# Softmax attention on one core: maxima transposed after their pass, one PSUM bank an image, mask on GpSimd, squares on ScalarE

### What does this kernel compute?

```python
q = q * cos + _rotate_half(q) * sin
k = k * cos + _rotate_half(k) * sin
k = jnp.repeat(k, NREP, axis=1)
v = jnp.repeat(v, NREP, axis=1)
scores = jnp.einsum('bhtd,bhsd->bhts', q, k) / jnp.sqrt(jnp.float32(HD))
causal = jnp.tril(jnp.ones((Tx, Tx), dtype=bool))
scores = jnp.where(causal[None, None], scores, jnp.float32(-1e+30))
att = jax.nn.softmax(scores, axis=-1)
y = jnp.einsum('bhts,bhsd->bhtd', att, v).transpose(0, 2, 1, 3).reshape(Bx, Tx, Cx)
x = x + y @ wo.T
flat = _rmsnorm(x, ln2_w).reshape(-1, Cx)
probs = jax.nn.softmax(flat @ router_w.T, axis=-1)
```

### What was edited?

The maxima of all images get a buffer of their own (`mx`, now cleared by GpSimd after `hz1` instead of at the start), and their transposes run in one go behind the pass into banks 0 to 3, copied by ScalarE a pair of images at a time; the next image's scores wait for the reductions alone, and the filler matmuls (`keep_busy`) inside the pass go. In the second pass the mask matmuls go; GpSimd zeroes the masked exponentials instead (`causal`), and `weigh` waits for it. Weighed values, sums and projection of one image share one bank, with four images in flight, and `project` runs three images back. ScalarE takes the squares and their sums for the first three pairs of images (`squares`), and VectorE's order behind the loop changes.

```diff
--- before.py
+++ after.py
@@ -40,7 +40,7 @@
 EARLY = 6
 FT = (0, 1, 2, 6)
 QK = (5, 0)
-FILLS = 13
+FILLS = 12
 
 
 ROOT = {}
@@ -92,7 +92,7 @@
             "z1", "zT_mm", "zT", "gv_mm", "v_sb", "zv_mm", "zv", "p_mm", "p_sb", "lo_mm", "hz1", "h1",
 
             "xn", "z2", "xT_mm", "xT", "v_mm", "vall", "qk_mm", "rope_cs", "keys", "s_mm", "nmax", "mT_mm", "mT",
-            "st_mm", "p_exp", "y_mm", "y_rec", "y_sb", "pr_mm", "x2",
+            "st_mm", "p_exp", "p_sel", "sq", "mx0", "y_mm", "y_rec", "y_sb", "pr_mm", "x2",
 
             "xr", "rT_mm", "rT", "lg_mm", "lg_max", "lg_exp", "wp3", "wT_mm", "wT", "up0_mm", "up_mm", "silu", "bw", "hh",
             "dn_mm", "ym", "ymT_mm", "h2",
@@ -153,7 +153,7 @@
         Vall = sb("Vall", [P, NT, NKV, 2 * HD])
 
         mT = sb("mT", [128, B, N])
-        mx = sb("mx", [P, 2, 2, 128])
+        mx = sb("mx", [P, B, 2, 128])
         SP_ = sb("SP_", [128, 2, 2, NH, 3 * P])
         mask = sb("mask", [P, P], BF16)
         PT = SP_[0:P, 0]
@@ -277,7 +277,7 @@
             fills = [(hid[D:D + 2, :], 1.0), (mhalf[:, :], -0.5), (GC[D:128, :], 0.0),
                      (TA[D:128, :], 0.0), (TA[D:D + 1, :], 1.0), (PB[D:128, :, :], 0.0), (TB[D:128, :], 0.0),
                      (TB[D:D + 1, :], 1.0), (ms[D:128, :], 0.0), (ms[D:D + 1, :], 1.0), (ones[:, :], 1.0),
-                     (Vall[:, :, :, :], 0.0), (mx[:, :, :, :], 0.0)]
+                     (Vall[:, :, :, :], 0.0)]
             for n, (ap, value) in enumerate(fills):
 
                 if n:
@@ -296,6 +296,7 @@
 
             pool.wait_ge(S["z1"], PAIRS)
             nc.gpsimd.tensor_tensor(HZ[:, :, :], H[:, :, :], Z[:, :, :], ALU.add).then_inc(S["hz1"], 1)
+            nc.gpsimd.memset(mx[:, :, :, :], 0.0).then_inc(S["mx0"], 1)
             for g in range(PAIRS):
                 inv_root("xn", g, r2)
             inv_root("z2", 0, rstd, NT)
@@ -305,7 +306,19 @@
                 nc.gpsimd.tensor_tensor(TB[:, g * CW:(g + 1) * CW], kcs[:, g % 2, 0, :], kcs[:, g % 2, 1, :], ALU.add
                                         ).then_inc(S["keys"], 1)
 
-            for g in range(PAIRS):
+            def causal(b):
+
+                pool.wait_ge(S["p_exp"], b + 1)
+                for k in range(2):
+                    block = PT[:, b % 2, :, 2 * k * P:(2 * k + 1) * P]
+                    last = nc.gpsimd.affine_select(block, block, [[0, NH], [1, P]], ALU.is_ge, 0.0, 0, -1)
+                last.then_inc(S["p_sel"], 1)
+
+            for b in range(B):
+                causal(b)
+                if b == 5:
+                    inv_root("xr", 0, r2)
+            for g in range(1, PAIRS):
                 inv_root("xr", g, r2)
             for name in ("z3", "z4", "y"):
                 for g in range(PAIRS):
@@ -353,14 +366,24 @@
             act.wait_ge(S["v_mm"], 1)
             nc.scalar.copy(Vall[:, :, :, 0:HD].rearrange("p t k e -> p (t k) e"), bank(4, P, NT * NKV, HD)).then_inc(S["vall"], 1)
 
-            for b in range(B):
-                act.wait_ge(S["mT_mm"], b + 1)
-                nc.scalar.copy(mT[:, b, :], ps[:, 4 * (b % 2), 3 * P:5 * P]).then_inc(S["mT"], 1)
+            for g in range(PAIRS):
+                act.wait_ge(S["mT_mm"], g + 1)
+                nc.scalar.copy(mT[:, 2 * g:2 * g + 2, :].rearrange("p b n -> p (b n)"), bank(g, 128, CW)).then_inc(S["mT"], 1)
+
+            def squares(g):
+                act.wait_ge(S["x2"], 2 * g + 2)
+                for t in range(4 * g, 4 * g + 4):
+                    last = nc.scalar.activation(Z[:, t, :], Y[:, t, :], ACT.Square, accum_out=r2[:, t:t + 1])
+                last.then_inc(S["sq"], 1)
+
             for b in range(B):
                 act.wait_ge(S["st_mm"], b + 1)
                 after(act, "y_mm", b - 1)
                 nc.scalar.activation(PT[:, b % 2, :, :], ps[0:P, 0:NH, 0:3 * P], ACT.Exp, scale=HD ** -0.5
                                      ).then_inc(S["p_exp"], 1)
+                if b in (4, 6):
+                    squares((b - 4) // 2)
+            squares(2)
 
             for g in range(PAIRS):
                 act.wait_ge(S["rT_mm"], g + 1)
@@ -587,20 +610,24 @@
                 last.then_inc(S["rope_cs"], 1)
 
             def head_columns(b, t):
-                return mx[:, b % 2, t, :].rearrange("p (h o) -> p h o", h=NH)[:, :, 0]
-
+                return mx[:, b, t, :].rearrange("p (h o) -> p h o", h=NH)[:, :, 0]
+
+            dve.wait_ge(S["mx0"], 1)
             for b in range(B):
                 dve.wait_ge(S["s_mm"], b + 1)
-                after(dve, "mT_mm", b - 1)
                 bk = 4 * (b % 2)
                 V_.tensor_reduce(head_columns(b, 0), ps[0:P, bk:bk + NH, 0:P], axis=X, op=ALU.max)
                 V_.tensor_reduce(head_columns(b, 1), ps[0:P, bk:bk + NH, P:3 * P], axis=X, op=ALU.max).then_inc(S["nmax"], 1)
 
+
             def mean_square(g):
                 t = slice(4 * g, 4 * g + 4)
-                dve.wait_ge(S["x2"], 2 * g + 2)
-                link(V_.tensor_tensor(Z[:, t, :], Y[:, t, :], Y[:, t, :], ALU.mult))
-                link(V_.tensor_reduce(r2[:, t], Z[:, t, :], axis=X, op=ALU.add))
+                if g == PAIRS - 1:
+                    dve.wait_ge(S["x2"], 2 * g + 2)
+                    link(V_.tensor_tensor(Z[:, t, :], Y[:, t, :], Y[:, t, :], ALU.mult))
+                    link(V_.tensor_reduce(r2[:, t], Z[:, t, :], axis=X, op=ALU.add))
+                else:
+                    dve.wait_ge(S["sq"], g + 1)
                 V_.tensor_scalar(r2[:, t], r2[:, t], 1.0 / D, 1e-6, ALU.mult, ALU.add).then_inc(S["var"], 1)
 
             def router_input(g):
@@ -612,34 +639,34 @@
 
 
             def normalise(b):
-                bk = 4 + 2 * (b % 2)
+                bk = 4 + b % 4
                 dve.wait_ge(S["y_mm"], b + 1)
-                V_.reciprocal(yrec[:, b % 2, :], ps[:, bk + 1, 0:N]).then_inc(S["y_rec"], 1)
+                V_.reciprocal(yrec[:, b % 2, :], ps[:, bk, N:2 * N]).then_inc(S["y_rec"], 1)
                 dve.wait_ge(S["y_rec"], b + 1)
+                after(dve, "pr_mm", b - 1)
                 V_.tensor_tensor(yT[:, b % 2, :], ps[:, bk, 0:N], yrec[:, b % 2, :], ALU.mult).then_inc(S["y_sb"], 1)
 
             def residual(b):
-                bk = 4 + 2 * (b % 2)
                 dve.wait_ge(S["pr_mm"], b + 1)
-                V_.tensor_tensor(Y[:, 2 * b:2 * b + 2, :], ps[0:P, bk, N:N + 2 * D].rearrange("p (t d) -> p t d", t=2),
+                V_.tensor_tensor(Y[:, 2 * b:2 * b + 2, :], ps[0:P, 4 + b % 4, 2 * N:2 * N + 2 * D].rearrange("p (t d) -> p t d", t=2),
                                  Z[:, 2 * b:2 * b + 2, :], ALU.add).then_inc(S["x2"], 1)
 
-            for b in range(B - 1):
-                if b:
-                    residual(b - 1)
+            for b in range(B):
+                if b > 1:
+                    residual(b - 2)
+                if b in (5, 7):
+                    mean_square((b - 5) // 2)
                 normalise(b)
-                if b in (3, 5):
-                    mean_square((b - 3) // 2)
-                if b in (4, 6):
-                    router_input((b - 4) // 2)
-            normalise(B - 1)
+                if b == 6:
+                    router_input(0)
             residual(B - 2)
+            router_input(1)
+            residual(B - 1)
             mean_square(2)
-            residual(B - 1)
             mean_square(3)
             router_input(2)
+            router_input(3)
             link(V_.tensor_tensor(H[:, :, :], H[:, :, :], Y[:, :, :], ALU.add))
-            router_input(3)
 
             dve.wait_ge(S["lg_mm"], 1)
             link(V_.tensor_reduce(sm[:, 0, :], bank(4, P, NT, NE), axis=X, op=ALU.max))
@@ -1039,9 +1066,7 @@
             def scores(b):
 
                 bk = 4 * (b % 2)
-                if b > 1:
-                    keep_busy(2, bk + 1)
-                after(pe, "mT", b - 1)
+                after(pe, "nmax", b - 1)
                 for t in range(2):
                     for h in range(NH):
                         rows, a = slice(32 * h, 32 * h + 32), (2 * b + t) * P
@@ -1055,18 +1080,21 @@
 
             def maxima_to_rows(b):
 
-                pe.wait_ge(S["nmax"], b + 1)
                 for t in range(2):
-                    last = nc.tensor.transpose(ps[:, 4 * (b % 2), (3 + t) * P:(4 + t) * P], mx[:, b % 2, t, :], ident[0:P, 0:P])
-                last.then_inc(S["mT_mm"], 1)
+                    last = nc.tensor.transpose(ps[:, b // 2, (2 * (b % 2) + t) * P:(2 * (b % 2) + t + 1) * P],
+                                               mx[:, b, t, :], ident[0:P, 0:P])
+                if b % 2:
+                    last.then_inc(S["mT_mm"], 1)
 
             keep_busy(9, 3)
             pe.wait_ge(S["keys"], PAIRS)
             pe.wait_ge(S["vall"], 1)
-            scores(0)
-            for b in range(1, B):
+            for b in range(B):
                 scores(b)
-                maxima_to_rows(b - 1)
+            pe.wait_ge(S["nmax"], B - 1)
```

(33 more changed lines are left out.)

### What did one profiled run look like?

How to read it: one execution, slowest core, us unless ns; L and a number is a source line. 1 busy time by engine, 2 the same in 40 slices (tenths; PEclk the granted TensorE clock), 3 DMA queues, 4 the chain that set the end, 5 groups by cost and what they waited for, 6 DMA issues and landing times.

```text
span 384.1 us, 7095 instructions
## 1 busy us (share of the span) xinstructions
PE 305.5 (80%) x2879; PEld 173.2 (45%) x2879; DVE 218.4 (57%) x692; ACT 150.0 (39%) x224; POOL 45.3 (12%) x51
## 2 busy tenths in 40 slices
PE   0727749897995879999999683989999999647991
PEld 0317636465774724333333360345555555413560
DVE  0074397672589274676669759123553637764456
ACT  1012100013331224123323311698888987458420
POOL 8234053200013000000002100000010101100012
PEclk9966758999997557999999966699999999888898
DMA  8997000000000000000000003000000000000001
GB/s 240 330 241 193 0 0 2 0 2 3 3 3 0 2 1 0 2 0 1 2 0 2 0 0 41 23 2 2 2 1 2 2 2 3 2 0 0 2 5 37
DMA packets 10257, 11.02 MB, mean 29 GB/s; under 512 B 8098, under 2 KB 8357, under 8 KB 9971
## 3 DMA queue, kind: packets, MB, share of 16 engines
q1 hardware_dynamic: 9072, 8.06, 8.7%
q10 hardware_dynamic: 819, 2.38, 1.8%
q0 software_dynamic: 336, 0.16, 0.3%
HBM read 10.06 MB, written 0.69 MB: 28 GB/s over the span
## 4 chain that ended last, share of the span: by engine, by line
PE 51%; DVE 23%; ACT 12%; issue 6%; POOL 5%; DMA 2%; POOLq 0%; SPq 0%; DVEq 0%; ACTq 0%
PE ps L223 48%; ACT SP_ L417 6%; DVE Z L513 3%; DVE yrec L617 2%; POOL rstd L292 2%; DVE up_sb L709 2%; ACT LQ_ L437 2%; DVE stat L497 1%; DMA qrows<-qp 1%; PE ps L1250 1%; DVE mv L503 1%; DVE up_sb L713 1%; ACT mT L411 1%; ACT up_sb L374 1%; DVE SP_ L584 1%
## 5 line engine op out<-in xcount | busy, mean ns | idle before, releaser
L417 ACT ACTIVATE SP_<-ps 128x1152 f32<-128x1152 f32 x64 | 68.8, 1131 | 19.0 <-PE ps L223 18.9
L223 PE MATMUL ps<-TA,w 64*128 64x384 f32 (+1 forms) x240 | 63.5, 627 | 8.1 <-ACT LQ_ L437 3.6
L292 POOL TENSOR_TENSOR rstd<-rstd,mhalf 96x4 f32<-96x4 f32 (+1 forms) x17 | 19.0, 1116 | 257.3 <-DVE rstd L508 257.3
L223 PE MATMUL ps<-RH,LQ_ 102*128 102x384 bf16 x192 | 40.7, 342 | 8.3 <-DMA LQ_<-qrows 6.7
L374 ACT ACTIVATE up_sb<-ps 128x384 f32<-128x384 f32 (+1 forms) x44 | 21.6, 492 | 56.9 <-PE ps L223 54.9
L223 PE MATMUL ps<-SP_,c 128*32 128x192 f32 x768 | 38.8, 336 | 1.4 <-DVE mT L776 0.6
L223 PEld LDWEIGHTS ps<-TA,w 64*128 64x128 f32 (+1 forms) x240 | 22.3, 217 | 29.0 <-issue 11.9
L223 PEld LDWEIGHTS ps<-SP_,c 128*32 128x32 f32 x768 | 22.9, 111 | 15.8 <-issue 10.9
L223 PEld LDWEIGHTS ps<-RH,LQ_ 102*128 102x128 bf16 x192 | 16.1, 101 | 28.8 <-issue 12.1
L709 DVE TENSOR_TENSOR up_sb<-up_sb,ps 128x384 f32<-128x384 f32 (+1 forms) x33 | 18.1, 550 | 13.7 <-ACT up_sb L374 13.4
L223 PE MATMUL ps<-up_sb,c 128*64 128x192 f32 (+1 forms) x176 | 24.0, 352 | 1.9 <-DVE up_sb L713 1.9
(11 more groups left out here) (233 smaller groups left out, 450.0 us busy)
## 6 DMA issues: line engine op xcount, KB each, us to landing
LQ_<-in_rep_dram SPq DMA_DIRECT2D x8, 576.0 KB, 20.1
w<-in_w_dram ACTq DMA_DIRECT2D x1, 1345.5 KB, 11.1
c<-in_c_dram SPq DMA_DIRECT2D x1, 1177.0 KB, 15.5
xP<-in_patches_dram SPq DMA_DIRECT2D x3, 256.0 KB, 4.1
xP<-in_patches_dram ACTq DMA_DIRECT2D x3, 256.0 KB, 6.9
out_dram<-Y SPq DMA_DIRECT2D x8, 48.0 KB, 1.6
qrows<-qp SPq DMA_DIRECT2D x2, 144.0 KB, 4.6
LQ_<-qrows SPq DMA_DIRECT2D x16, 18.0 KB
```

What stands on the lines that cost most here:

```text
L223: return nc.tensor.matmul(out_, lhsT, rhs, start=start, stop=stop, **k)
L292: nc.gpsimd.tensor_tensor(part, part, mhalf[:, 0:tiles], ALU.pow).then_inc(S["rstd"], 1)
L417: nc.scalar.activation(TH[:, r % 4, :, :], ps[:, 3 * (r % 2):3 * (r % 2) + 3, 0:CW], ACT.Tanh).then_inc(S["tanh"], 1)
```

### What were the times without the change?

| what | value |
| --- | --- |
| time, median of 3 | 387.64 us |
| the profiled execution: its own time, its span | 386.22 us, 384.1 us |
| busy in the span | TensorE 305.5, VectorE 218.4, ScalarE 150.0, GpSimd 45.3 us |
| maxima pass, 74.5 to 88 us | TensorE 11.83 of 13.50 us busy, VectorE 10.35, granted clock 1.00 |
| softmax loop, 98 to 116 us | TensorE 16.94 of 18.00 us busy, VectorE 12.29, granted clock 1.00 |
| its end, 116 to 126 us | TensorE 4.89 of 10.00 us busy, VectorE 8.85, granted clock 0.75 |
| router and first experts, 126 to 150 us | TensorE 20.77 of 24.00 us busy, granted clock 0.54 |
| last image's reciprocal starts | 118.62 us |
| last transposes for the router start | 125.47 us |
| router matmuls start | 126.94 us |

### What was expected?

The prediction took hand-overs between engines, at full clock, as the bound. Pass and loop start 2.9 us plus loop 6 us, less about 0.9 us at the end, gave 8 us saved: 379.6 us, range 375.5 to 384.5.

### What happened to the run time?

New time over old: 0.971, so faster.

The changed kernel takes 375.38 us (median of 4 runs, 375.29 to 377.03), against 387.15 us for the kernel before on the same chip (median of 4, 385.99 to 387.69). The ratio is 0.971, with a 95% interval of 0.967 to 0.975: faster by 10 to 13 us. Some executions of a kernel fall in a slower state of the chip, and the ratios are taken over the others. The profiled execution took 375.3 us, its span is 373.6 us, 10.5 us less than before.

The account below looks back on a forecast made before the run.

Parts of the forecast that it names:

- the loop's steady pace: Softmax loop: without mask matmuls and projection waits, eight images at 2.75 us each instead of 3.54 us save 6 us.
- the wait of the last weighing: End of the softmax loop: the last image's weighing waits for its GpSimd selections, losing one to two us.
- the start of the loop: Beginning of the softmax loop: perhaps 0.4 us saved, beside about 2.5 us in the maxima pass.
- The selections on GpSimd: Softmax loop, between exponential and weighing: two take 1 to 2 us an image, sized from a 1.0 us addition, below the period.
- the moved squares and addition: Behind the softmax loop: moving this work gains half a microsecond at the end.
- The other side: Pass and loop: without fillers TensorE, about 70% busy, loses its clock; time ends near 392 us; chance of slower 0.08.

### Why was the prediction right?

The kernel became faster by about 11 us because TensorE has less to do, and less to wait for, in two stages: the pass over the maxima (16.87 to 13.59 us), where an image no longer waits for ScalarE's copy and VectorE's reductions set the pace, and the softmax loop (28.02 to 23.30 us), which runs at the pace of TensorE's own queue. The forecast was 379.6 us, 8 us less, with a range from 375.5 to 384.5 us. The measured ratio of 0.971, put on the 387.64 us from which the forecast started, gives 376.4 us; the median itself, 375.38 us, is 0.1 us below the range. The direction and the mechanisms held; several sizes were off.

That the sum came so near is in part luck. The forecast took 6 us for the loop's steady pace and one to two back for the wait of the last weighing, about 4.5 us together; the loop gave 4.72 us, because the first was too much by 1.1 us and the second by 0.9 to 1.9 us. What came beyond the forecast is 0.4 us in the pass, 0.8 us behind the loop, and 0.9 us in the router and first experts that the change is not shown to have caused.

**The pass, forecast as 2.9 us with the start of the loop, gave 3.28 us.** The reading was that an image waited for ScalarE's copy of the maxima and would wait only for VectorE's reductions afterwards, at 1.47 us an image instead of 1.84 us. Eight times that difference is 3.0 us, not the 2.5 us that the forecast put down, and the reductions came every 1.38 us. With the new pass alone in the old kernel the pass took 13.58 us and the loop stayed at 28.03 us. What the forecast did not separate is that two edits are needed. Taking only the filler matmuls out of the old pass left it at 16.86 us, and putting them back into the new one made it 15.47 us: free while a copy is waited for, and 1.88 us of cost once it is not, since TensorE's own work is then more than VectorE's.

**The loop, forecast as 6 us at 2.75 us an image, has the forecast period, 2.77 us, and gave 4.72 us in all.** That TensorE's own queue sets the pace is shown from both sides. With the projection put two images back again the period was 3.55 us, since the projection then waited 0.70 us for VectorE, and the loop took 27.23 us. With the mask matmuls put back the period was 3.13 us and the loop took 26.17 us. So each half of the change to the loop is worth 0.8 or 1.9 us without the other, and 4.72 us come of both: the later projection makes the missing matmuls count. (The layout with one bank an image was in both and was not tested by itself.) The step that failed is the count of images. The forecast multiplied the steady gain, near 0.8 us, by eight; there are seven steps from the first image to the last, and the first three of them took 2.94, 2.95 and 3.37 us even before, against 2.49 us each after. The sum of the seven gains, worked out from the starts of the key scores, is 4.87 us, and the last image gave back 0.15 us of it. These are starts of the key scores of images 1, 2, 4 and 5, before and after:

```profile
89.18 0.75 PE L223 MATMUL ps<-up_sb,TB 32*96 32x192 f32 x16
92.12 0.75 PE L223 MATMUL ps<-up_sb,TB 32*96 32x192 f32 x16 [1.22 <-ACT SP_ L362]
...
98.44 0.75 PE L223 MATMUL ps<-up_sb,TB 32*96 32x192 f32 x16
101.98 0.75 PE L223 MATMUL ps<-up_sb,TB 32*96 32x192 f32 x16
```

```profile
85.65 0.75 PE L223 MATMUL ps<-up_sb,TB 32*96 32x192 f32 x16
88.14 0.75 PE L223 MATMUL ps<-up_sb,TB 32*96 32x192 f32 x16 [1.25 <-ACT SP_ L382]
...
93.12 0.75 PE L223 MATMUL ps<-up_sb,TB 32*96 32x192 f32 x16
95.89 0.75 PE L223 MATMUL ps<-up_sb,TB 32*96 32x192 f32 x16
```

**The selections on GpSimd, forecast as 1 to 2 us a pair and one to two at the end of the loop, cost almost nothing.** One takes 0.525 us, half of the addition from which it was sized, so a pair lies at the low edge of the forecast. In the loop they are done before the weighing comes up in TensorE's queue, and the last weighing waited 0.24 us. When they were put off by 0.95 us in every image, the loop grew by 1.86 us in all.

**Behind the loop, the forecast gave half a microsecond to the moved squares and addition; the stretch became 1.34 us shorter, from 9.74 to 8.40 us.** Putting the addition ahead of the last router input again cost 0.95 us there. Putting the squares of three pairs back on VectorE cost 1.85 us there and 0.48 us in the loop, the latter by a wait for GpSimd, whose inverse root then held up an image's selections. The two add up to more than 1.34 us; other instructions of VectorE were moved as well, and what each of these cost was not measured. Work taken off VectorE was worth more there than the forecast allowed.

**The other side, that TensorE would lose its clock without the fillers in the pass, did not happen, but the fillers that were kept are needed.** The forecast put TensorE at about 70% busy in the pass; it was busy for 12.30 of 13.60 us, and the granted clock was 1.00 through pass and loop. With the 9 fillers ahead of the pass and the 4 ahead of the loop, which the change kept, left out, a profiled execution had half the clock from 74 to about 102 us, and pass and loop took 8.8 us more together. It was one of the longest of ten runs; the shortest five took 377.47 to 382.95 us, still more than any run of the changed kernel. The forecast saw the danger in the pass itself; in that execution it came with a gap of 3 us ahead of the pass.

Of the 10.5 us between the two profiled spans, pass, loop and the stretch behind it make 9.34 us. The router and first experts make 0.94 us, with the half clock returning to full after 24 instead of 27 us. Profiles of kernels with the same code there ranged from 22.4 to 24.1 us, so that part is not shown to be the change's.

A version that beats both was found: with 19 fillers in TensorE's gaps behind the loop the kernel took 372.52 us (ratio to the kernel before 0.965, 0.961 to 0.968), since the router's matmuls ran at full clock, 2.88 instead of 5.29 us.

### What carries over to other kernels?

Ask of each matmul taken out whether its engine's queue would otherwise be waiting: here 0.36 us an image of mask matmuls were worth that only because the projection had been moved back an image, and two fillers an image in the maxima pass cost nothing until the wait that hid them was gone. Work moved to an idle engine between two stages is nearly free as long as the consumer comes up later in its queue than the work ends; read that distance from the timeline, and look at the first and last turns of the loop by themselves. When a stage behind a busy loop is short of matmuls, look at the granted clock of the next stage, since that one pays.

### What did the runs show of the hardware that was not expected?

The granted clock was 0.50 or 1.00, with other values only in windows in which it changed. The Trainium skill, "TensorE: Matmul & The Clock Gate", Part 1: The HAM clock gate, says the same: two levels, 1.2 and 2.4 GHz, and that the throttled state is the default, which activity releases. The windows here agree on two levels, one half of the other; no run shows them in GHz. The release is less plain: after the loop of the changed kernel the clock stayed at half until about 134 us, with TensorE busy for 4.65 of 4.70 us between 117.3 and 122 us, and in the profiled execution without the fillers ahead of pass and loop it stayed at half for some 27 us of both. What in these stages lets it rise was not found.

Small fp32 weight loads that follow the bf16 fillers came 0.42 us after the loads before them, with no other engine to wait for (the fillers put back into the new pass, row at 79.11 us). TensorE's matmuls had no idle time there: two fillers took 0.60 us from 78.58 us, and the next matmuls began at 79.12 us. The gap in the loads is not shown to cost anything by itself.

What ran at half clock differed between executions: from 334 to 340 us the granted clock was 0.91 in the kernel with 19 fillers behind the loop and 0.50 in the one with 21 more. The part of the span outside the four stages, whose code is the same in all kernels but for the clearing of `mx`, took 304.4 to 305.7 us in twelve of the profiles and 309.2 us in two, that one among them. A median that moves by two or three microseconds was therefore read together with the length of the stage that the edit touched.
